# An eight-batch adaLN block on one core: attention in single slots, and in pairs of slots

## What was changed

Slots are worked in pairs (duos). TensorE does the scores of two slots one behind the other, then the filler units of both, then the transposes of both, then the value products of the pair before. Scores of the pair fill both banks of ps_scores and the turned probabilities both banks of ps_turned, so the attention's output goes into the two filler banks: the value products wait until both banks are evicted, and the next filler unit waits until VectorE has copied the output out of them. Minima, reciprocals, the copies of the turned probabilities and of the output are one instruction for two slots where the shapes allow; ScalarE places the two exponentials of the next pair behind its first filler units. The probabilities go from three buffers of a slot to two of a pair; to pay for that the counts of the spiking part (spikes) move into other buffers, the loading of W_fc is split in three, and a few units of the last iteration change slot.

```diff
 HEAVY = PAIRS * (SEL // P)
 SLOTS = LIGHT + HEAVY
+DUOS = SLOTS // 2
 SCALE = DH ** -0.5
...
-        ps_pT = ps_turned[:, :, 0:SEL]
-        ps_oT = ps_turned[:, :, SEL:SEL + P]
-        ps_unit = [ctx.enter_context(nc.psum_tensor(f"ps_unit{i}", [P, 512], F32)) for i in range(BANKS)]
+        ps_units = ctx.enter_context(nc.psum_tensor("ps_units", [P, BANKS, 512], F32))
+        ps_unit = [ps_units[:, i, :] for i in range(BANKS)]
...
+            def copy_pT(n, slots):
                 act.wait_ge(pT_ready, n + 1)
-                if isinstance(n, int) and n == 0:
+                if n == 0:
                     act.wait_ge(zero_rows_stored, 16)
                     act.wait_ge(out_zeroed, 32)
                 else:
                     act.wait_ge(oT_ready, n)
-                if s < LIGHT:
-                    act.activation(probsT[:, 0:6 * W].rearrange("p (i c n) -> p c i n", i=3, c=2),
-                                   ps_pT[:, :, 0:3 * W].rearrange("p c (i n) -> p c i n", i=3),
+                if slots[0] < LIGHT:
+                    act.activation(probsT[:, 0:12 * W].rearrange("p (i j n) -> p j i n", i=3, j=4),
+                                   ps_turned.rearrange("p c (a i n) -> p (c a) i n", a=2, i=4)[:, :, 0:3, :],
                                    ACT.Copy).then_inc(pT_copied, 1)
                 else:
-                    act.activation(probsT[:, :].rearrange("p (c n) -> p c n", c=2), ps_pT,
+                    act.activation(probsT[:, :], ps_turned.rearrange("p c n -> p (c n)"),
                                    ACT.Copy).then_inc(pT_copied, 1)
 
             def iteration(segment, b, first=False, last=False):
-                for s in range(SLOTS):
-                    n = SLOTS * b + s
-                    if first and s in (1, 2):
-                        routed_weights(s - 1)
-                    if not (first and s == 0):
-                        copy_pT(n - 1, slot_at(s - 1, last))
-                    if not (last and s + 2 >= SLOTS):
-                        exp_step(n + 2, slot_at(s + 2, last))
-                    for u in slot_units(s, first, last):
-                        unit(segment, b, u)
-                    if not (last and s + 1 >= SLOTS):
-                        normalize(n + 1, slot_at(s + 1, last))
+                for k in range(DUOS):
+                    n = DUOS * b + k
+                    normalize(n, duo_slots(k, last))
+                    if not (first and k == 0):
+                        copy_pT(n - 1, duo_slots(k - 1, last))
+                    due = [] if last and k + 1 >= DUOS else [0, 1]
+                    for s in (2 * k, 2 * k + 1):
+                        if first and s in (1, 2):
+                            routed_weights(s - 1)
+                        for u in slot_units(s, first, last):
+                            unit(segment, b, u)
+                            if due and u[0] != "FD":
+                                a = due.pop(0)
+                                exp_step(n + 1, a, duo_slots(k + 1, last)[a])
+                    for a in due:
+                        exp_step(n + 1, a, duo_slots(k + 1, last)[a])
 
...
             def fill(segment, b, unit):
 
                 bank, before = bank_use(segment, b, unit)
-                if not (isinstance(before, int) and before == 0):
+                in_banks[bank] = before + 1
+                if before > 0:
                     pe.wait_ge(drained[bank], before)
+                if attended[0] > 0:
+                    pe.wait_ge(oT_copied, attended[0])
+                    attended[0] = 0
                 return ps_unit[bank], filled[bank]
 
...
+            def turn(n, slots):
 
 
                 pe.wait_ge(probs_ready, n + 1)
                 if n > 0:
                     pe.wait_ge(pT_copied, n)
-                if n > 1:
-                    pe.wait_ge(oT_copied, n - 1)
-                for i in range(3 if s < LIGHT else 4):
-                    for c in range(2):
-                        run = (i - 1) % 3 if s < LIGHT else i ^ 2 * c
-                        rows = slice(c * W, (c + 1) * W)
-                        ins = pe.transpose(ps_pT[:, c, i * W:(i + 1) * W],
-                                           probs[rows, probs_buffer(n), run * P:(run + 1) * P], ident[rows, rows])
+                for a, s in enumerate(slots):
+                    for i in range(3 if s < LIGHT else 4):
+                        for c in range(2):
+                            run = (i - 1) % 3 if s < LIGHT else i ^ 2 * c
+                            rows = slice(c * W, (c + 1) * W)
+                            ins = pe.transpose(ps_turned[:, c, a * SEL + i * W:a * SEL + (i + 1) * W],
+                                               probs[rows, n % 2, a, run * P:(run + 1) * P], ident[rows, rows])
                 ins.then_inc(pT_ready, 1)
 
...
+            def attend(segment, b, n, slots, ps_out):
+
 
                 pe.wait_ge(pT_copied, n + 1)
                 if n > 0:
                     pe.wait_ge(oT_copied, n)
-
+                if ps_out is ps_units:
+                    for bank in range(BANKS):
+                        pe.wait_ge(drained[bank], in_banks[bank])
+                    attended[0] = n + 1
                 halves = [slice(i * W, (i + 1) * W) for i in range(2)]
-                if s < LIGHT:
...
             def iteration(segment, b, first=False, last=False):
-                for s in range(SLOTS):
-                    n = SLOTS * b + s
-                    if not (last and s + 2 >= SLOTS):
-                        scores(segment, b, n + 2, slot_at(s + 2, last))
-                    for u in slot_units(s, first, last)[BANKS if first and s == 0 else 0:]:
+                for k in range(DUOS):
+                    n = DUOS * b + k
+                    if not (last and k + 1 >= DUOS):
+                        scores(segment, b, n + 1, duo_slots(k + 1, last))
+                    units = slot_units(2 * k, first, last) + slot_units(2 * k + 1, first, last)
+                    for u in units[BANKS if first and k == 0 else 0:]:
                         unit(segment, b, u)
-                    turn(n, slot_at(s, last))
-                    if not (first and s == 0):
-                        attend(segment, b, n - 1, slot_at(s - 1, last))
+                    turn(n, duo_slots(k, last))
+                    if not (first and k == 0):
+                        attend(segment, b, n - 1, duo_slots(k - 1, last), ps_units)
                 if not last:
                     wait_drained(pe, segment, b, *PROJECTED_AHEAD)
 
...
+            def invert(n):
                 dve.wait_ge(exp_ready, n + 1)
-                dve.reciprocal(row_inv[:, n % 3, :], row_sum[:, n % 3, :]).then_inc(inv_ready, 1)
-
-            def copy_out(n, s):
+                dve.reciprocal(row_inv[:, n % 2, :, :], row_sum[:, n % 2, :, :]).then_inc(inv_ready, 1)
+
+            def copy_out(n, slots, ps_out):
 
                 dve.wait_ge(oT_ready, n + 1)
-                dve.wait_ge(pT_copied, min(n + 2, SLOTS * B))
-                dst, (p, m) = (loT, divmod(s, T)) if s < LIGHT else (hoT, divmod(s - LIGHT, SEL // P))
-                dve.tensor_reduce(dst[:, p, m * P:(m + 1) * P], ps_oT.rearrange("p g n -> p n g"), AX.X,
-                                  ALU.add).then_inc(oT_copied, 1)
+                out = ps_out[:, :, 0:2 * P].rearrange("p g (a n) -> p a n g", a=2)
+                if slots[1] - slots[0] == T:
+                    p, m = divmod(slots[0], T)
+                    dst = loT[:, p:p + 2, m * P:(m + 1) * P]
+                else:
+                    dst, (p, m) = (loT, divmod(slots[0], T)) if slots[0] < LIGHT else (hoT, divmod(slots[0] - LIGHT, 2))
+                    dst = dst[:, p, m * P:(m + 2) * P].rearrange("p (a n) -> p a n", a=2)
+                dve.tensor_reduce(dst, out, AX.X, ALU.add).then_inc(oT_copied, 1)
 
...
             def iteration(segment, b, first=False, last=False):
-                for s in range(SLOTS):
-                    n = SLOTS * b + s
-                    if not (last and s + 1 >= SLOTS):
-                        invert(n + 1, slot_at(s + 1, last))
-                    if not (last and s + 2 >= SLOTS):
-                        minimum(n + 2, slot_at(s + 2, last))
-                    if not (first and s < 2):
-                        copy_out(n - 2, slot_at(s - 2, last))
-                    for u in slot_units(s, first, last):
-                        unit(segment, b, u)
-                    stages(segment, b, s, first, last)
+                for k in range(DUOS):
+                    n = DUOS * b + k
+                    if not (first and k < 2):
+                        copy_out(n - 2, duo_slots(k - 2, last), ps_units)
+                    if not (last and k + 1 >= DUOS):
+                        minimum(n + 1, duo_slots(k + 1, last))
+                    for s in (2 * k, 2 * k + 1):
+                        for u in slot_units(s, first, last):
```

(146 more changed lines are left out.)

111 lines of the change are left out of this document (47 added, 64 removed).

## The program it belongs to

```python
h = layernorm(x) * (1 + ca) + sa
q, k, v = split(layernorm(h) * ln_g + ln_b) @ wqkv_l
lo = softmax(q * scale @ window3(k)) @ window3(v)          # light: 64 x 192 a head and window
hq, hk, hv = rms(h[iq]) @ wq_h, split(rms(h[ikv]) @ wkv_h) # heavy: 256 routed rows
ho = softmax(hq * scale @ hk) @ hv
x = x + ga * (lo @ wo_l + scatter(ho @ wo_h, iq))
h2 = layernorm(x) * (1 + cb) + sb
y = square(relu(h2 @ W_fc.T)) @ W_proj.T
x = x + gb * spike_count(y, steps=5) / 5
```

## Baseline

| what | before |
|---|---|
| times of 3 runs | 864.72, 866.68, 911.29 us, median 866.68 us |
| span of the profiled execution | 871.5 us |
| granted TensorE clock, mean | 0.973 |
| TensorE matmul busy | 811.0 us, 93%, 8722 instructions |
| VectorE busy | 606.4 us, 70%, 1922 instructions |
| ScalarE busy | 613.0 us, 70%, 1752 instructions |
| GpSimd busy | 215.0 us, 25% |
| chain that ended last | PE 76%, DVE 13%, ACT 3%, issue 3% |

### Its profile

How to read it: one execution, slowest core, us unless ns; L and a number is a source line. 1 busy time by engine, 2 the same in 40 slices (tenths; PEclk the granted TensorE clock), 3 DMA queues, 4 the chain that set the end, 5 groups by cost and what they waited for, 6 DMA issues and landing times.

```text
span 871.5 us, 23252 instructions
## 1 busy us (share of the span) xinstructions
PE 811.0 (93%) x8722; PEld 618.2 (71%) x8722; DVE 606.4 (70%) x1922; ACT 613.0 (70%) x1752; POOL 215.0 (25%) x273
## 2 busy tenths in 40 slices
PE   5877899999999999999999999999999999989886
PEld 2555667687777877678777877678777876768776
DVE  5787855885678756886668857896668766553665
ACT  3556667788578866788578866788578876588633
POOL 3213031112512133212422123212432033100345
PEclk8968999999999999999999999999999999999998
DMA  8410110200131012200121012200131011200110
GB/s 318 155 43 14 62 56 14 80 3 25 38 102 47 18 33 68 92 2 26 38 98 50 2 50 68 93 2 26 38 98 50 2 38 44 92 2 2 38 31 26
DMA packets 32863, 45.32 MB, mean 52 GB/s; under 512 B 3320, under 2 KB 28160, under 8 KB 32528
## 3 DMA queue, kind: packets, MB, share of 16 engines
q1 hardware_dynamic: 29632, 37.53, 12.8%
q0 software_dynamic: 2304, 6.29, 2.3%
q10 hardware_dynamic: 816, 0.00, 0.0%
HBM read 32.52 MB, written 14.97 MB: 54 GB/s over the span
## 4 chain that ended last, share of the span: by engine, by line
PE 76%; DVE 13%; ACT 3%; issue 3%; another core or an unknown queue 2%; DMA 1%; POOL 0%; DVEq 0%; SPq 0%; ACTq 0%; POOLq 0%
PE ps_unit L1118 29%; PE ps_y L1256 11%; PE ps_turned L1318 7%; PE ps_unit L1176 5%; PE ps_scores L1292 5%; PE ps_turned L1340 5%; PE ps_turned L1355 4%; PE ps_unit L1181 3%; PE ps_scores L1301 3%; DVE row_min L1608 1%; ACT probs L1027 1%; DVE xa L1437 1%; DVE h L1449 1%; DVE loT L1625 1%
## 5 line engine op out<-in xcount | busy, mean ns | idle before, releaser
L1027 ACT ACTIVATE probs<-ps_scores,row_min 128x192 f32<-128x192 f32 (+2 forms) x384 | 161.3, 425 | 99.0 <-DVE row_min L1608 52.7
L1037 ACT ACTIVATE probs<-probs,row_inv 128x192 f32<-128x192 f32 (+2 forms) x384 | 155.6, 457 | 0.0
L1608 DVE TENSOR_REDUCE row_min<-ps_scores 128x2 f32<-128x512 f32 (+1 forms) x128 | 78.5, 613 | 48.9 <-PE ps_scores L1301 21.5
L1118 PE MATMUL ps_unit<-xT,wqkv 128*128 128x512 f32 x384 | 105.5, 411 | 4.7 <-ACT late L978 1.4
L1318 PEld LDWEIGHTS ps_turned<-ident,probs 64*128 64x128 f32 x1280 | 56.1, 139 | 75.2 <-issue 68.9
L1318 PE MATMUL ps_turned<-ident,probs 64*128 64x64 f32 x1280 | 81.4, 238 | 20.7 <-DVE loT L1625 11.9
L1256 PE MATMUL ps_y<-wprojT,hid_parts 128*128 128x256 f32 x720 | 99.2, 287 | 0.0
L1256 PEld LDWEIGHTS ps_y<-wprojT,hid_parts 128*128 128x128 f32 x720 | 91.2, 189 | 11.0 <-issue 4.9
L1118 PE MATMUL ps_unit<-h_parts,wfcT 128*128 128x512 f32 x336 | 92.1, 406 | 1.5 <-DVE h_parts L1527 0.8
L1118 PEld LDWEIGHTS ps_unit<-xT,wqkv 128*128 128x128 f32 x384 | 69.2, 190 | 30.0 <-issue 10.6
L1048 ACT ACTIVATE probsT<-ps_turned 128x384 f32<-128x384 f32 x128 | 62.0, 484 | 28.6 <-PE ps_turned L1345 27.7
(11 more groups left out here) (197 smaller groups left out, 1614.2 us busy)
## 6 DMA issues: line engine op xcount, KB each, us to landing
xa<-in_L_attn_x SPq DMA_DIRECT2D x8, 512.0 KB, 4.1
normed_rows<-hn SPq DMA_DIRECT2D x8, 512.0 KB, 2.9
lx<-in_L_attn_x SPq DMA_DIRECT2D x8, 512.0 KB, 3.9
out_x<-spikes SPq DMA_DIRECT2D x15, 256.0 KB, 2.2
hn<-routed_out SPq DMA_DIRECT2D x7, 512.0 KB, 4.1
routed_out<-zero_rows SPq DMA_DIRECT2D x14, 256.0 KB, 4.1
full<-mod_rows SPq DMA_DIRECT2D x7, 256.0 KB, 4.3
gate_a<-mod_rows SPq DMA_DIRECT2D x8, 128.0 KB, 4.0
```

What stands on the lines that cost most here:

```text
L1027: ins = act.activation(probs[:, probs_buffer(n), probs_columns(s, part)], ps_scores[:, part, lo:hi], ACT.Exp, bias=row_min[:, n % 3, part: ...
L1037: ins = act.activation(rows, rows, ACT.Identity, scale=row_inv[:, n % 3, part:part + 1])
L1118: ins = pe.matmul(ps, w(wi, k, w_cols), a(ai, k, a_cols), start=(n == 0), stop=(n == 3 * KD - 1))
L1608: ins = dve.tensor_reduce(row_min[:, n % 3, :], ps_scores[:, :, lo:hi], AX.X, ALU.min)
```

## Measured

New time over old: 1.0508, so slower.

The changed kernel took 909.85 us (median of 4 runs, 909.21 to 910.47) against 866.78 us before: a ratio of 1.0508, 95% interval 1.0492 to 1.0524. It is slower by 43 us. One of the four runs before, of 911.29 us, was a slow one, and the ratio leaves it out. The forecast was 848 us, in a range of 820 to 882.

The account below looks back on a forecast made before the run. The prediction took TensorE to bound the kernel: 867 us, less 50 us from fewer changes of shape, plus 32 us for two new meetings per pair, gave about 848 us, range 820 to 882.

Parts of the forecast that it names:

- pairs save 50 us inside TensorE's own order: TensorE's changes between full-array products and 64-row work: two slots pay 0.52 us once, 96 x 0.52 = 50 us off the path.
- the two new meetings on the filler banks cost 32 us: Value products wait for both filler banks' eviction, the next filler for the copy out: together 0.33 us per pair, 32 us.
- TensorE bounds the kernel: Where the change acts, TensorE is busy 93% of the span and carries 76% of the chain of waits.
- The fixed cost of an excursion from the full-array products: In one slot's 1.24 us on TensorE, 0.72 us is streamed; 0.52 us is paid at shape changes, whatever the instruction count.
- I put both at 0.33 us per pair as an average: Average price of waiting for filler-bank eviction and for the pair's copy out, taken together: 0.33 us per pair, 32 us.
- the telling row in hand: A gathered tile ended at 337.89 but was evicted only at 339.76, against some 0.5 us of transposes in between.
- off the path: Merged copies and minima on ScalarE and VectorE were taken to lie off the path that sets the time.
- about 0.8 us: VectorE's copy out for a pair: twice one slot's 0.42 us, with only some 0.6 us of scores to hide it.
- The strongest way to the other side: VectorE or ScalarE behind at most meetings: about 0.9 us a pair, 86 us, 903 us; chance of over 2% slower 0.23.
- half the pairs late: Milder form of the strongest way to the other side: VectorE or ScalarE late in half the pairs, about 880 us.

## Review

### Why the prediction was wrong

The forecast had two terms: pairs save 50 us inside TensorE's own order, and the two new meetings on the filler banks cost 32 us. It said 848 us; the kernel took 909.85 us against 866.78 us. Both terms have the right sign. The cost was too small by more than half, the gain too large, and the cost outweighs it.

The main cause of the slowdown is that the attention's output shares the two filler banks, so that TensorE must stop twice for each pair: until the last filler units are evicted, and until the output is copied out. TensorE's idle time grew from 60.5 to 132.3 us; 50.0 us stand at the first stop and 25.8 us at the second, where the kernel before idled for 1.2 and 2.2 us. With the output sent to two idle banks in 52 of the 96 pairs, and all else left as changed, the kernel took 875.96 us: 34 of the 43 us came back. With the sharing alone, in single slots, it took 1076.99 us in its one run.

- That TensorE bounds the kernel, and that leaving the full-array products half as often shortens its work, held. TensorE's busy time fell by 34.6 us.
- The fixed cost of an excursion from the full-array products, "0.52 us", was mis-sized. I took 0.28 us as the tail of one instruction and called the remainder fixed. A light pair free of bank waits took 1.98 us, and two light slots before took 2 x 1.15 us: 0.32 us is saved there, 0.15 us in a heavy pair (2.69 against 2 x 1.42 us), and 0.36 us on the average of all pairs by TensorE's whole busy time. The term is 35 us, not 50. The Trainium skill, TensorEngine Tiling (Array Packing), section Key Properties, says that a change of tiling mode drains TensorE; the trace agrees that something is paid for each excursion, 0.32 us for a light one.
- The step that failed is the price of the two stops, "I put both at 0.33 us per pair as an average". The waits at the two stops come to 50.0 + 25.8 = 75.8 us, 0.79 us a pair instead of 0.33. I had the telling row in hand, a gathered tile evicted 1.9 us after its end with only 0.5 us of transposes to hide it, and averaged it away as an exception. In eight of the twelve pairs of a middle iteration the unit that stands last makes a wait of at least 0.20 us, and as the list of units repeats in each iteration, so do these waits. In six of them the evicting engine began at once, and the wait is about what the eviction takes beyond the transposes: 1.48 us for the gathered tile, 0.20 to 0.50 us for the others. In the other two ScalarE came late: 1.29 us after the end of a transposed tile, as it was still at the feed-forward chunk ahead of it (a wait of 1.67 us), and 0.91 us after the end of another such chunk, as a query tile and exponentials of the next pair stood ahead of it (1.27 us).
- Two things were not in the sum at all. The transposes had waited for the copy of the output in the same banks, 18.5 us before, and no longer do, a gain; all their waits fell from 20.7 to 4.0 us. And the waits of filler units behind filler units rose from 20.6 to 33.3 us; 4.6 of these 33.3 us stand where TensorE waits for rows that VectorE normalizes, 0.77 us in each middle iteration. The forecast left what ScalarE and VectorE do off the path.
- Of the copy out, the instruction was forecast well: 0.69 us measured, "about 0.8 us" forecast. Behind the pair's scores TensorE still waits 0.2 to 0.3 us in seven pairs of a middle iteration, where VectorE comes at once, and about 1.1 us in the one pair where VectorE comes late. These waits add up to 25.8 us.
- The strongest way to the other side was named rightly, engines that come late to most meetings, with 0.9 us a pair and 903 us; its chance was put too low. Its reason holds in part. At the gathered tile, the row that it went by, ScalarE and VectorE were there at once, and the eviction itself is longer than the work that TensorE had left. At the other two of the three longest waits ScalarE was late, and its 1.29 and 0.91 us are 2.2 of the 6.6 us that the value products wait in a middle iteration. For the transposed tile that came from the order of its units and not from a backlog: with the tile ahead of the chunk, the wait there was 0.26 us. (For half the pairs late, the forecast's own prices of 0.9 and 0.33 us give 876 us and not 880.)

Sum by the profiled executions: 34.6 us less work and 71.8 us more idle time make the 37.2 us by which the spans differ. The Trainium skill, PSUM — Partial Sum Buffer, section PSUM bank collisions raise a hardware error, has the rule behind these waits: PSUM is guarded with semaphores by bank and quadrant. The trace shows what such guards cost here, 50 us at the value products.

Not everything is settled. When 52 of the 96 pairs were freed, the waits at the two stops fell by 51 us and the time by 34 us: the scores now waited 6.6 us for exponentials in place of 0.5 us, and the waits among the filler units and at the transposes grew by 9 us. How much of the waits that are left comes from working in pairs, and how much from the new order of work on ScalarE and VectorE, was not tried apart. A layout with no shared bank at all was not tried, so whether pairs would then beat the kernel before is open.

### What to carry to other kernels

A change that takes switches out of the busiest engine can pay for them with buffers that it has to share, and a shared buffer makes each use a meeting of engines. Price each meeting from the timeline: how long after the last producer its buffer is really free, less the work that the waiting engine has left in between; see whether the engine that frees it comes at once or is still at other work; and take it unit by unit from the list that repeats, not as one average. If a row shows a wait of 1.5 us, ask how often in the schedule that row stands.

### What the runs showed that was not expected

- A meeting on the banks cost about as much for one slot as for two: TensorE's idle time grew by 161 us over 192 meetings with single slots and shared banks (0.84 us each, in one run, with VectorE's copy also moved ahead) and by 71.8 us over 96 with pairs (0.75 us each).
- A wait that is moved off one meeting can show up at the next use of the same bank. Of two units moved ahead in their pair, the transposed tile cut its wait from 1.67 to 0.26 us; the gathered tile cut its from 1.48 to 0.26 us and made a new one of 0.92 us inside the pair. The kernel took 901.71 us and gained 8 us, where 14 us were expected.
- In the one run with single slots and shared banks TensorE's granted clock had a mean of 0.942, against 0.973 before, and as many matmuls were busy 854.1 us instead of 811.0 us. Why was not tried.
